# The last hidden rows stacked in one contraction, the queries' columns interleaved, ScalarE waiting for the stored rows, and the combine two steps later

## The diff under test

`stacked2` is new. The last, short block of hidden rows is written with `hi` in the lower and `lo` in the upper half of the partitions, and its weights are loaded into both halves, so that one contraction over 128 rows does what two did: two matmuls where there were three. For the experts this block has a tile of its own, `TAIL`, zeroed once; for the shared MLP it lies in `H.hi`. The queries' tile is read and written as pairs of neighbouring elements, each pair 16 elements after the one before, and `at_q_full` is now written with a step of two and read in sequence. ScalarE itself waits for the rows of the expert before to be stored, where GpSimd waited and passed it on. Rows are combined at steps 5 to 11 and after the last, where it was 3 to 10.

```diff
+
+def stacked2(nc, out, stationary, moving, last, **kw):
+
+    m_hi, m_lo = moving
+    nc.tensor.matmul(out, stationary, m_hi, start=False, stop=False, **kw)
+    return nc.tensor.matmul(out, stationary, m_lo, start=False, stop=last, **kw)
...
         WD = Split(ctx, nc, tag + "ex_down", [P, 2, D])
+        TAIL = sb("ex_tail", [P, CAP], F32R)
         XE = sb("ex_rows", [P, ST, D])
...
         s_ex_pad = sem("ex_pad")
+        s_tail = sem("ex_tail_zero")
         s_ewu, s_ewd, s_xe = sem("ex_wu_raw"), sem("ex_wd_raw"), sem("ex_rows")
...
         s_ybuf = sem("ybuf")
-        s_oe_free = sem("oe_free")
         s_exp, s_cw = sem("gap_exp"), sem("combine_w")
...
-        EH = [[m[:, i * CAP:(i + 1) * CAP] for i in range(2)] for m in (H.hi, H.lo)]
+        EH = [m[:, 0:CAP] for m in (H.hi, H.lo)]
+        LO = P // 2
+        assert IR <= LO and JR == LO
         hcols = lambda q: slice(q % HS * CHUNK, (q % HS + 1) * CHUNK)
...
-                ins = matmul3(nc, ps[:, 4 * CHUNK + a * D:4 * CHUNK + (a + 1) * D], pair(H, slice(0, m), cols),
-                              pair(SD, slice(0, m), q), q == 0 and a % 2 == 0, q == NJ - 1 and a % 2 == 1,
-                              skip_group_check=True)
+                o = ps[:, 4 * CHUNK + a * D:4 * CHUNK + (a + 1) * D]
+                if q < JF:
+                    ins = matmul3(nc, o, pair(H, slice(0, m), cols), pair(SD, slice(0, m), q),
+                                  q == 0 and a % 2 == 0, False, skip_group_check=True)
+                else:
+                    ins = stacked2(nc, o, H.hi[:, cols], pair(SD, slice(None), q), a % 2 == 1, skip_group_check=True)
             ins.then_inc(s_dn, 1)
...
             m = jrows(q)
-            sub_rounded(nc.vector, H.lo[0:m, hcols(q)], HF[0:m, q % 2, :],
-                        H.hi[0:m, hcols(q)]).then_inc(s_hlo, 1)
+            lo = H.lo[:, hcols(q)] if q < JF else H.hi[LO:P, hcols(q)]
+            sub_rounded(nc.vector, lo, HF[0:m, q % 2, :], H.hi[0:m, hcols(q)]).then_inc(s_hlo, 1)
...
                          ).then_inc(s_wd_raw, 16)
-            sp.dma_start(raw_dn[0:JR, JF, :], w["shared_w_down"][JF * P:J, :]).then_inc(s_wd_raw, 16)
+            for z in range(2):
+                sp.dma_start(raw_dn[z * LO:z * LO + JR, JF, :], w["shared_w_down"][JF * P:J, :]).then_inc(s_wd_raw, 16)
             if fill_xbuf:
...
                 sp.dma_start(raw_wd[:, 0, :], src[0:P, :]).then_inc(s_ewd, 16)
-                sp.dma_start(raw_wd[0:IR, 1, :], src[P:I, :]).then_inc(s_ewd, 16)
+                for z in range(2):
+                    sp.dma_start(raw_wd[z * LO:z * LO + IR, 1, :], src[P:I, :]).then_inc(s_ewd, 16)
...
         def _(pool):
-            open_at_one(pool, s_oe_free)
             if fill_xbuf:
...
             nc.gpsimd.memset(raw_wd[:, 1, :], 0.0).then_inc(s_ex_pad, 1)
+            nc.gpsimd.memset(TAIL[:].bitcast(F32), 0.0).then_inc(s_tail, 1)
             ln.inverse_root(nc.gpsimd, C, 0)
...
             up_lo(1)
-            pool.wait_ge(s_sd_hi, 2)
-            sub_rounded(nc.gpsimd, SD.lo[:, 0:JF, :], raw_dn[:, 0:JF, :], SD.hi[:, 0:JF, :]).then_inc(s_sd_lo, 1)
-            sub_rounded(nc.gpsimd, SD.lo[0:JR, JF, :], raw_dn[0:JR, JF, :], SD.hi[0:JR, JF, :]).then_inc(s_sd_lo, 1)
+            pool.wait_ge(s_sd_hi, 1)
+            sub_rounded(nc.gpsimd, SD.lo[:], raw_dn[:], SD.hi[:]).then_inc(s_sd_lo, 1)
             ln.inverse_root(nc.gpsimd, C, 2)
...
                     weights_up(e + 1)
-                pool.wait_ge(s_ybuf, 16 * (e + 1))
-                pool.nop().then_inc(s_oe_free, 1)
...
             expert(E - 1)
+            pool.wait_ge(s_ybuf, 16 * E + 1)
             for t in range(NT):
...
         def _(act):
-            open_at_one(act, *[s_eo] * 3, s_ehhi)
+            open_at_one(act, *[s_eo] * 3, s_ehhi, s_ybuf)
...
                 if k == 0:
-                    act.wait_ge(s_wd_raw, 32)
-                    split_hi(SD.hi[:, 0:JF, :], raw_dn[:, 0:JF, :]).then_inc(s_sd_hi, 1)
-                    split_hi(SD.hi[0:JR, JF, :], raw_dn[0:JR, JF, :]).then_inc(s_sd_hi, 1)
+                    act.wait_ge(s_wd_raw, 48)
+                    split_hi(SD.hi[:], raw_dn[:]).then_inc(s_sd_hi, 1)
                     up_hi(2)
...
             def weights_down(e):
-                act.wait_ge(s_ewd, 32 * (e + 1))
+                act.wait_ge(s_ewd, 48 * (e + 1))
                 act.wait_ge(s_edn, 1 + ST * e)
...
                 cols = slice((z // 2) * HALF, (z // 2 + 1) * HALF)
-                split_hi(EH[0][z % 2][0:m, cols], HF[0:m, z % 2, 0:HALF]).then_inc(s_ehhi, 1)
+                to = EH[0] if z % 2 == 0 else TAIL
+                split_hi(to[0:m, cols], HF[0:m, z % 2, 0:HALF]).then_inc(s_ehhi, 1)
...
-                act.wait_ge(s_oe_free, 1 + e)
+                act.wait_ge(s_ybuf, 1 + 16 * e)
                 for s in range(ST):
...
             rows(0)
+            act.wait_ge(s_tail, 1)
             with act.Fori(0, E - 1) as e:
...
                 dve.wait_ge(s_ehhi, 1 + 4 * e + z + 1)
-                sub_rounded(nc.vector, EH[1][z % 2][0:m, cols], HF[0:m, z % 2, 0:HALF],
-                            EH[0][z % 2][0:m, cols]).then_inc(s_ehlo, 1)
+                hi, lo = (EH[0][:, cols], EH[1][:, cols]) if z % 2 == 0 else \
+                         (TAIL[0:IR, cols], TAIL[LO:LO + IR, cols])
+                sub_rounded(nc.vector, lo, HF[0:m, z % 2, 0:HALF], hi).then_inc(s_ehlo, 1)
...
             rows(0)
+            dve.wait_ge(s_tail, 1)
             with dve.Fori(0, E - 1) as e:
...
                     dve_y(dve, 2)
-                if 3 <= k < 11:
-                    combine((2 * (k - 3), 2 * (k - 3) + 1))
+                if 5 <= k < 12:
+                    combine((2 * (k - 5), 2 * (k - 5) + 1))
...
             dve_hlo(dve, NCH - 1, NJ - 1)
+            combine((NT - 2, NT - 1))
             dve.wait_ge(s_comb, 2 * NT)
...
                 if k == 2:
-                    pe.wait_ge(s_sd_lo, 2)
+                    pe.wait_ge(s_sd_lo, 1)
                     pe.wait_ge(s_rank, 6 + 1)
...
                     o = bank(EOB[s], D)
-                    for i, m in enumerate((P, IR)):
-                        ins = matmul3(nc, o, (EH[0][i][0:m, s * P:(s + 1) * P], EH[1][i][0:m, s * P:(s + 1) * P]),
-                                      pair(WD, slice(0, m), i), i == 0, i == 1)
-                    ins.then_inc(s_edn, 1)
+                    rows = slice(s * P, (s + 1) * P)
+                    matmul3(nc, o, (EH[0][:, rows], EH[1][:, rows]), pair(WD, slice(None), 0), True, False)
+                    stacked2(nc, o, TAIL[:, rows], pair(WD, slice(None), 1), True).then_inc(s_edn, 1)
...
         q_quarter = lambda r: slice(r * CHUNK, (r + 1) * CHUNK)
-        q_full = lambda r: QF[:, r % QS, :].rearrange("p (c b i) -> p c b i", c=QC, b=2 * NW)
-        q_cols = lambda q, r: q[:].rearrange("p w b (i c) -> p c (w b) i", c=QB)[:, r * QC:(r + 1) * QC]
+        q_full = lambda r: QF[:, r % QS, :].rearrange("p (i c) -> p i c", c=QC)
+        q_cols = lambda q, r: q[:].rearrange("p w b (i c) -> p (w b i) c", c=QB)[:, :, r * QC:(r + 1) * QC]
...
                     dve.wait_ge(s_pr_lo, m - QS + 1)
-                nc.vector.tensor_tensor(QF[:, r % QS, :].rearrange("p (c t) -> p c t", c=QC),
+                nc.vector.tensor_tensor(q_full(r).rearrange("p i c -> p c i"),
                                         bank(bank_of(query_tile(0) + r)).rearrange("p (c t) -> p c t", c=QC),
```

## The program it belongs to

```python
def moe(x, router, w_up_gate, w_down, shared_up, shared_down):   # T=2048, d=256
    # E=8 experts, top 2, I=176 hidden, J=704 shared hidden, capacity C=640
    buf[expert, slot] = x[token]                 # scatter of the rows
    gate, up = split(buf @ w_up_gate)            # 8 x (640 x 256 @ 256 x 352)
    out_buf = (silu(gate) * up) @ w_down         # 8 x (640 x 176 @ 176 x 256)
    y[token] += cw[token, k] * out_buf[expert, slot]      # gather, k = 0, 1
    return y + (silu(x @ shared_gate) * (x @ shared_up)) @ shared_down

x = x + 0.5 * moe(layernorm(x), ...)
x = x + attention(layernorm(x), ...)             # 16 heads of 128, causal, 256 tokens
x = x + 0.5 * moe(layernorm(x), ...)
```

## The kernel as it stood

| what | value |
|---|---|
| median of three timed executions | 1143.32 us |
| the profiled execution | 1137.06 us, span 1135.3 us |
| PE busy | 1032.4 us (91%), 6849 matmuls |
| DVE, ACT, POOL busy | 713.9, 625.4, 380.6 us |
| PE busy, 300 to 850 us (attention) | 97.23 of the first 100 us, 288.08 of the next 300, 97.06 of the next 100, 47.38 of the last 50 |
| PE busy, 100 to 150 us (expert loop) | 50.00 of 50 us |
| PE busy, 1072.7 to 1135 us (last two chunks) | 50.63 of 62.3 us |
| `at_q_hi` on ACT, 128x512, x64 | mean 1127 ns |
| `at_q_lo` on DVE, 128x512, x64 | mean 1152 ns |
| `at_q_full` on DVE, 128x512, x64 | mean 691 ns |
| `at_v_hi` on ACT, `at_v_lo` on DVE, 128x512, written in sequence | mean 599 and 692 ns |
| `f_gathered` on POOL, x64 | mean 1077 ns |

### One profiled run, no edit

How to read it: one execution, slowest core, us unless ns; L and a number is a source line. 1 busy time by engine, 2 the same in 40 slices (tenths; PEclk the granted TensorE clock), 3 DMA queues, 4 the chain that set the end, 5 groups by cost and what they waited for, 6 DMA issues and landing times. The chain is left out here.

```text
span 1135.3 us, 22041 instructions
## 1 busy us (share of the span) xinstructions
PE 1032.4 (91%) x6849; PEld 925.5 (82%) x6849; DVE 713.9 (63%) x1865; ACT 625.4 (55%) x1467; POOL 380.6 (34%) x407
## 2 busy tenths in 40 slices
PE   5989999947899999999999989999999699799995
PEld 4878988746798988988989989989899578788884
DVE  7744453668667667676676676766766685454364
ACT  4335663223676665676666657656666433465521
POOL 4762232736441150311233102412112267222173
PEclk9998999978899999999999999999999899899998
DMA  9324542332210111000110000100010312445243
GB/s 315 112 101 138 159 137 71 97 110 92 74 38 1 39 58 36 37 37 37 55 37 37 37 0 37 55 37 28 9 38 1 96 43 98 134 137 165 77 127 96
DMA packets 83285, 86.17 MB, mean 76 GB/s; under 512 B 15345, under 2 KB 68897, under 8 KB 83233
## 3 DMA queue, kind: packets, MB, share of 16 engines
q1 hardware_dynamic: 66592, 58.25, 16.6%
q0 software_dynamic: 6144, 16.79, 4.6%
q10 hardware_dynamic: 10496, 10.49, 2.7%
HBM read 42.51 MB, written 26.21 MB: 61 GB/s over the span
## 5 line engine op out<-in xcount | busy, mean ns | idle before, releaser
L1188 POOL TENSOR_SCALAR at_weights<-at_weights,at_rsum 128x128 f32<-128x128 f32 (+1 forms) x128 | 96.6, 767 | 450.2 <-DVE at_rsum L1371 450.1
L1266 ACT ACTIVATE at_weights<-at_weights,at_neg_max 128x128 f32<-128x128 f32 (+1 forms) x256 | 113.7, 451 | 2.8 <-DVE at_neg_max L1364 2.8
L1375 DVE SCALAR_TENSOR_TENSOR at_headT_lo<-ps,at_bias,at_headT_hi 128x512 fp32r<-128x512 f32 x64 | 48.1, 751 | 83.6 <-ACT at_headT_hi L1289 83.6
L1283 ACT ACTIVATE at_q_hi<-at_q_full 128x512 fp32r<-128x512 f32 x64 | 72.1, 1127 | 51.5 <-DVE at_q_full L1384 51.5
L349 ACT ACTIVATE f_silu<-ps 128x512 f32<-128x512 f32 (+1 forms) x48 | 28.7, 599 | 120.0 <-PE ps L43 120.0
L41 PE MATMUL ps<-at_xT_hi,at_wq_hi 128*128 (+1 forms) x256 | 77.7, 304 | 14.4 <-DVE at_k_lo L1375 7.8
L770 DVE TENSOR_TENSOR f_prod<-f_silu,ps 128x320 f32<-128x320 f32 x64 | 31.3, 489 | 85.8 <-PE ps L43 56.3
L514 POOL DMA_INDIRECT f_gathered<-expert_out,f_gather_ix_all x64 | 68.9, 1077 | 41.5 <-DMA expert_out<-f_ex_out 22.6
L1261 ACT ACTIVATE at_weightsT_hi<-ps 128x384 fp32r<-128x384 f32 x128 | 55.9, 490 | 45.3 <-PE ps L1543 45.3
L41 PE MATMUL ps<-at_weightsT_hi,at_v_hi 128*128 128x256 f32 (+1 forms) x256 | 68.7, 268 | 11.7 <-DVE at_q_lo L52 11.2
L1364 DVE CUSTOM_DVE_ANT_0 at_weights<-ps,causal 128x128 f32<-128x128 f32 (+1 forms) x256 | 76.1, 353 | 3.4 <-PE ps L43 2.9
(11 more groups left out here) (182 smaller groups left out, 3628.2 us busy)
## 6 DMA issues: line engine op xcount, KB each, us to landing
f_ex_rows<-expert_in SPq DMA_DIRECT2D x16, 640.0 KB, 4.4
expert_out<-f_ex_out ACTq DMA_DIRECT2D x16, 640.0 KB, 3.3
at_xT_pair_hi<-at_xT_hi SPq DMA_DIRECT2D x16, 512.0 KB, 3.1
at_xT_pair_lo<-at_xT_lo SPq DMA_DIRECT2D x16, 512.0 KB, 3.8
expert_in<-zeros SPq DMA_DIRECT2D x2, 2560.0 KB, 17.1
f_raw_wu<-in_L_ffn_w_up_gate SPq DMA_DIRECT2D x32, 128.0 KB, 2.5
f_raw_up<-n_L_ffn_shared_w_up_gate SPq DMA_DIRECT2D x8, 320.0 KB, 4.1
x<-in_L_attn_x SPq DMA_DIRECT2D x4, 512.0 KB, 6.0
```

The source lines that it names most:

```text
L1188: nc.gpsimd.tensor_scalar(PR[:, u, 0, cols], PR[:, u, 0, cols], RS[:, u, 0, t:t + 1], None, ALU.mult).then_inc(s_norm[0], 1)
L1266: nc.scalar.activation(PR[:, u, b, cols], PR[:, u, b, cols], ACT.Exp, bias=NM[:, u, b, t:t + 1], scale=-1.0, accum_out=SUM[:, b, t:t + 1]) ...
L1283: nc.scalar.activation(q_cols(Q.hi, r), q_full(r), ACT.Copy).then_inc(s_pr_hi, 1)
L1375: nc.vector.scalar_tensor_tensor(out=lo, in0=bank(b), scalar=bias, in1=hi.bitcast(F32), op0=ALU.add, op1=ALU.subtract).then_inc(s_pr_lo, 1)
```

## On the chip

Faster: a run takes 6.0% less time than it did.

The changed kernel took 1075.64 us (median of four, 1073.62 to 1077.19); the kernel before, measured beside it, 1146.46 us (1138.36 to 1155.98). The ratio is 0.9396 with an interval from 0.9351 to 0.944. The profiled execution has a span of 1074.6 us, against 1135.3. So the two traces differ by 60.7 us and the medians by 70.8: the trace of before is of an execution of 1137.06 us, some 9 us under its median. The other 10 us lie in executions of which no trace is kept. They go with TensorE's mean granted clock: of further executions of the kernel before one took 1134.38 us at 0.969 and one 1149.72 us at 0.948, while the changed kernel's four lie between 0.965 and 0.971.

A forecast was written before the change was run, and what follows sets the result against it. TensorE was taken to bound nearly all of the attention and expert loop, the chain of gathers a mixture layer's end. Savings of 27 + 23 + 12 + 2 = 64 us gave 1079 us, between 1061 and 1102.

The forecast's parts named there:

- the experts: Expert loop: down tile of five 128-row matmuls takes 0.6 us, not 1.1; expert 11.86 to about 10.2 us, 27 in all.
- the queries: Attention: pair writes cut hi and lo to about 0.60 and 0.69 us, ending TensorE's 11.2 us wait; about 23 us saved.
- the layers' ends: End of each mixture layer: combined later, only combine and update follow the last gather; 6 us, twice, 12 in all.
- the shared MLP: Shared MLP: its stacked last rows were to give 2 us more.
- the rival in which the bias write would slow down: Attention queries: pairs no faster, bias write 0.69 to 1.15 us, expert loop at old pace; 1158 us; slower by over 1%: 0.01.
- ScalarE's own wait costs nothing: Expert loop: ScalarE itself waiting for the stored rows costs nothing, since the store is long done.

## Afterwards

### Why the prediction was right, and where a step of it missed

The forecast was 1079 us, between 1061 and 1102, made of 27 us from the experts, 23 from the queries, 12 from the layers' ends and 2 from the shared MLP. It came to 1075.6 us from 1146.5. The main cause is two parts of about the same size. With the experts' last 48 rows contracted by themselves again, the kernel took 1103.2 us, 27.6 more; with the queries written as single elements again, it took 1106.6 us, 31.0 more. The first of them needed GpSimd to be freed of its wait for the stored rows: with that wait back the kernel took 1088.4 us, 12.8 more. The two traces differ by 60.7 us, close under the 64 of the sum. The medians differ by 70.8; the further 10 us, which go with a lower granted clock in most executions of the kernel before, no term of the sum foresaw. That the time came out within 4 us of the forecast is in part luck: the layers' ends brought 7.8 us and not 12, the queries 31.0 and not 23.

- **Experts: right in mechanism and size.** The claim was that a down tile of six matmuls lost 0.2 us at each change between 48 and 128 rows, and not through its number of matmuls. Six matmuls that all have 128 rows, with zeros in the unused ones, took 0.70 us a tile and 1076.2 us in all, against 1075.6 with the stacked five. Six with 48 rows in three of them took 1.09 us a tile and 1103.2 us. So the stacking itself, one matmul fewer, brought nothing that can be measured; making all contractions equally tall brought it all. In the traces before and after, the two expert loops became 13.8 and 13.3 us shorter, 27.1 where 27 was forecast. The Trainium skill ("TensorEngine Tiling (Array Packing)", Key Properties) says that changing the tiling mode, as against the tile, drains TensorE. The starts around each change lie 0.20 and 0.23 us apart and 0.12 otherwise, some 0.2 us lost per change, which agrees with it; that contractions of 48 and of 128 rows run in different modes is an inference.
- **Experts: what the turn ends on.** The forecast was that only 1.65 of the 2.6 us per expert would come through to the loop's turn, the time from one expert's up stage to the next, since ScalarE empties the output tiles no sooner after the up stage. The turn was put at 10.2 us and is 10.27; the up stage waits 0.46 us for ScalarE to empty output tiles (`f_ex_out`). It is also why the kernel with six matmuls over 128 rows, whose down stage is 0.6 us longer in matmul time, is no slower: its turn is 10.27 us too, without that wait.
- **Queries: right in mechanism.** The claim was that pairs of neighbouring elements are written nearly as fast as a row in sequence, so that TensorE's wait of 11.2 us behind them goes. hi and lo were expected at 0.60 and 0.69 us and took 0.67 and 0.74; the bias write kept its 0.69. The attention was to lose 23 us and lost 23.2. So the rival in which the bias write would slow down, as it now has a step of two, fell. The Trainium skill ("SBUF — State Buffer", Door 1: The DMA port swizzle) says that lines are 16 bytes long and that two accesses to one line are needed to keep full speed. The rows agree: with elements 16 apart ScalarE's write took 1.13 us, with pairs 0.67, near the 0.60 of a write in sequence.
- **Queries: a gain that was not in the sum.** With the old layout the median rose by 31.0 us, not 23. In the profiled execution 3 us of that were the clock: behind two of the seven waits of 1.6 to 1.7 us TensorE's granted clock fell to 0.50. That execution was the fastest of four, which lie between 1102.1 us at a mean granted clock of 0.963 and 1111.3 at 0.953, a spread of 9 us; the changed kernel and the five others without these waits spread over 2.4 to 4.0 us each. So the waits cost more than their length, and how much differs from execution to execution.
- **The layers' ends: the step that missed in size.** The sum took 6 us per layer, on the view that the combine alone held the last update 8.0 us behind the last gather. The two ends are 9.7 us shorter, but with the combine moved back alone they grow by only 5.6 in the profile, and the kernel by 7.8, to 1083.4 us. Two things were not counted. The gathers run 1.4 us longer in the second layer when the combine is late (44.5 us between first and last start against 43.1), and 2.1 in the first. And 2.6 of the 8.0 us do not come back with the combine alone: the update then follows the gather by 5.4 us. With the combine moved back TensorE's last 20 matmuls started within 2.3 us, 0.12 us apart at full clock. In the kernel before they were 24, three over 64 rows for each tile, and took 4.8 us, as the granted clock from 1126.2 to 1130.2 us was 0.50. Of the 2.5 us between the two the clock is an estimated 2.0, half of the 4.0 us at 0.50.
- **"ScalarE's own wait costs nothing": right, but half of the story.** It was not seen that freeing GpSimd of that wait was a condition for the shorter turn. With GpSimd waiting again the kernel took 1088.4 us, 12.8 more. In the kernel before the store of an expert's rows landed 3.3 us after its issue, and GpSimd, whose next work came 3.8 us after it, never waited. At the shorter turn the store is issued together with the next weights' transfers and lands after 4.4 to 4.6 us: with GpSimd waiting again, it waited for the store in 5 of the first layer's turns, and TensorE behind it. The sum contained the effect without naming it, since it took the turn as ScalarE and TensorE set it.
- **Shared MLP: right in size, not placed.** 2 us were forecast; without the stacking the kernel took 1078.4 us, 2.8 more. In the trace only 1.4 of its 3.4 us lie ahead of the expert loops, and 1.6 lie in a loop that the stacking does not touch.

The parts undone one by one add up to 82 us and the change to 71, mainly because freeing GpSimd and the equal row counts share a gain: with the 48 rows back and GpSimd still free, the first layer's loop takes 105.4 us, nearly the 106.4 of the kernel before.

### What to carry to other kernels

If starts of matmuls are not evenly spaced, look at whether the row counts alternate: padding the short contraction with zeros to the height of its neighbours can give back as much as stacking it, with less rework. When a stage gets shorter, go through every engine's waits once more for one that was just covered by the old length, and look at which transfers now run side by side: here a store that GpSimd waited for landed later once it met the next weights. Writes with a step of many elements are worth turning into pairs where the other side of the copy can take the permutation without loss.

### What the runs showed of the hardware

- Going from 128 to 48 rows and back costs TensorE 0.39 us (1.09 against 0.70 us for the same six matmuls of 256 columns). Going from 128 to 112 columns of weights and back costs nothing: in the up stage of the kernel before, all starts behind the first two are 0.14 to 0.15 us apart, over 128*128 and over 128*112 alike.
- Short waits cost clock, and not always: after waits of 1.6 to 1.7 us the granted clock fell to 0.50 for some 3 us twice in seven times, and in the kernel before, with the same seven waits, it stayed at 1.00 from 290 to 888 us. At the end of the second layer it fell after waits of 3.61 us (the kernel before) and 2.63 us (the changed one), and did not after one of 2.71 us (combine moved back). A wait that is judged by its own length is judged too cheap.
- The same store of 640 KB landed 3.3 us after its issue where the DMA share behind it was 0.63, and after 4.6 us where it was 0.97.
- VectorE's subtraction of two SBUF tiles, 0.48 us alone, does not finish while GpSimd's runs. Beside a GpSimd operation that ran to 108.82 us it began at 107.80 and ended at 109.17; beside one that ran to 110.93 it ended at 111.27: 0.35 and 0.34 us after the other was done. In the changed kernel a product of an SBUF tile and PSUM, started at 125.97 us beside a GpSimd operation of 125.52 to 126.81, took its 0.49 us as always. The Trainium skill ("SBUF — State Buffer", Who interferes with whom) calls the shared port pair an exclusive lock and says that VectorE with two SBUF inputs contends with a GpSimd instruction that reads SBUF; these rows agree.
